# Second attention's keys made first, in one unsplit pass, and later projections moved into the attention slots, in a two-layer attention kernel on eight cores

## The chip, the cores and the metric

The kernel runs on all 8 cores of one Trainium2 chip. Each core takes one half (256 rows) of one of four sequences, so there is no traffic between cores. The metric is the device time of the slowest core in microseconds (us). Engines are named as in the profile: PE is TensorE (PEld its weight loads), DVE is VectorE, ACT is ScalarE, POOL is GpSimd, SP is SyncE, which issues every DMA.

## The reference

The first layer is a transformer block with a self attention, a cross attention to an encoder and an MLP. The second layer attends once more to the same encoder, with one head of 512. All tensors are float32; H = 512, 16 heads of 32, 512 rows of x and of the encoder per sequence.

```python
ln_out = layernorm(hidden_states, ln1_s, ln1_b)
q, k, v = jnp.split(ln_out @ w_qkv + b_qkv, 3, axis=-1)
x = hidden_states + merge_heads(attention(split_heads(q), split_heads(k), split_heads(v), ltor_mask)) @ w_ao + b_ao
q = layernorm(x, ln2_s, ln2_b) @ w_q + b_q
k, v = jnp.split(encoder_states @ w_kv + b_kv, 2, axis=-1)
x = x + merge_heads(attention(split_heads(q), split_heads(k), split_heads(v), cross_mask)) @ w_co + b_co
x = x + gelu(layernorm(x, ln3_s, ln3_b) @ w1 + b1) @ w2 + b2
# second layer, with its own weights
probs = softmax((x @ w_q.T) @ (encoder_states @ w_k.T).T / sqrt(512))
x = x + alpha * (probs @ (encoder_states @ w_v.T)) @ w_o.T
```

## The kernel before, in words

**Numbers in two parts.** A projection's operands are split into a rounded part (HI, type fp32r) and its rest (LO). A product of two split operands is three passes, HI x HI, LO x HI and HI x LO (`PASSES`), over four chunks of 128 input features. These twelve matmuls are `PIECES`; one "piece" below is one of them, 128 x 512 or 128 x 256 columns.

**Weights.** Twenty blocks of 512 x 512 and the encoder come through three staging buffers (`staged`, loaded by SP, 1 MB each). One engine rounds a block into one of three slots of the ring `w` (`round_block`, `round_chunk`), another subtracts to get the rest (`rest_of_block` on POOL, `rest_of_chunk` on DVE). SP refills a staging buffer when the rests of the block in it are made (`w_lo`). POOL, ACT and DVE work through lists written out by hand, strictly in order.

**Start.** x's four row tiles are loaded, normalised on DVE, turned on PE (`turn_x(0)`, 16 transposes), scaled and rounded on ACT, and the rest is made on DVE. Then PE makes self_k (48 pieces), self_q (48 of 256 columns) and three of four row tiles of self_v (36).

**An attention** is eight slots; a slot takes four heads of 128 rows. PE makes the scores of slot n (`scores_of_four`), which wait until DVE has taken all of slot n-1; then it turns the probabilities of slot n-1 in two halves, multiplies those of slot n-2 with the values (`contexts`), and puts a filling after each half (`fill`). DVE applies the mask (`apply_mask`, L631) and takes the minimum (`add_away`, L642), four of each per slot; ACT does the exponentials and copies the turned probabilities. The filling of the first attention is the last tile of self_v and all of cross_k (`FILLED`), of the second the last tile of cross_v and all of last_k, the second layer's keys. A finished key product is rounded by ACT and its rest made by DVE at the head of a slot (`take_filled`), before DVE's masks.

**Between and behind the attentions** stand the output projection (`out_of`), the residual, the next normalisation, `turn_x`, and products that cover this chain on PE: three tiles of cross_v (36 pieces) and all of cross_q (48) after the first attention, all of last_v (48) after the second. Then comes the MLP (`hidden`, L1017, and `add_hidden`, L1028), and the second layer.

**PSUM** has eight banks; `BANKS` says which bank a product takes, and `free_work_bank` makes PE wait until the product before it in that bank is taken (`ready`). A core's own rows stand first in x.

Of the kernel before, what the change touches and what calls it, by code (L numbers as in the profile page):

```python
# [15 lines left out]
F32 = mybir.dt.float32  # L16
# [4 lines left out]
CORES = 8  # L21
P = 128
# [18 lines left out]
BLOCKS = ["self_k", "self_q", "self_v", "enc", "cross_k", "self_out", "cross_v", "cross_q", "last_k", "cross_out",  # L41
          "last_v", "w1_0", "w2_0", "w1_1", "w2_1", "w1_2", "w2_2", "w1_3", "w2_3", "last_q", "last_out"]
ENC = BLOCKS.index("enc")
WEIGHTS = [n for n in BLOCKS if n != "enc"]
W_SLOTS = 3
STAGES = 3


POOL_BOTH = ("cross_v", "cross_q", "cross_out", "last_v", "w1_0")
# [8 lines left out]
PRODUCTS = {"self_k": G, "self_q": G, "self_v": KT, "cross_k": G, "self_out": QT, "cross_v": KT - 1, "cross_q": G,  # L58
            "cross_v_end": 1, "last_k": G, "cross_out": QT, "last_v": KT,
            "hidden": M, "last_q": G, "last_ctx": C, "last_out": len(OUT_PARTS)}  # L60
FIRST = {name: sum(list(PRODUCTS.values())[:n]) for n, name in enumerate(PRODUCTS)}
LAST = {name: FIRST[name] + count - 1 for name, count in PRODUCTS.items()}

ROUNDED = sorted(o for name in ("self_k", "self_q", "cross_k", "cross_q", "last_k", "last_v", "hidden",
                                "last_q", "last_ctx")
                 for o in range(FIRST[name], LAST[name] + 1))
# [14 lines left out]
FILLED = {"self": (("self_v", KT - 1, 0, 1), ("cross_k", 0, 1, 1), ("cross_k", 1, 2, 2), ("cross_k", 2, 4, 2),  # L81
                   ("cross_k", 3, 6, 2)),
          "cross": (("cross_v", KT - 1, 0, 1), ("last_k", 0, 1, 1), ("last_k", 1, 2, 2), ("last_k", 2, 4, 2),
                    ("last_k", 3, 6, 2))}


CONTEXTS_AFTER = {"cross_v": [(SELF, n) for n in range(QUADS - 1)], "cross_out": [(CROSS, 0), (CROSS, 1)],
                  "last_v": [(CROSS, n) for n in range(2, QUADS - 1)]}
# [4 lines left out]
BIAS_AFTER = ["self_out", "last_k", "w1_1"]  # L93
# [8 lines left out]
BANKS = {"self_k": (6, 7, 0, 1), "self_q": (2, 3, 4, 5), "self_v": (6, 7, 6, 7), "cross_k": (7,) * G, "self_out": (0, 1),  # L102
         "cross_v": (7, 6, 0), "cross_q": (1, 2, 3, 4), "cross_v_end": (7,), "last_k": (7,) * G,
         "cross_out": (0, 1), "last_v": (7, 6, 7, 6), "hidden": (6, 7) * (M // 2), "last_q": (6, 7, 6, 7),
         "last_ctx": (6, 7, 6, 7), "last_out": (6, 7, 6)}
BANK = [bank for name in PRODUCTS for bank in BANKS[name]]
# [8 lines left out]
def number(name, i):  # L115

    apart = PRODUCTS.get(f"{name}_start", 0)
    if i < apart:
        return FIRST[f"{name}_start"]
    return FIRST[name] + i - apart if i - apart < PRODUCTS[name] else FIRST[f"{name}_end"]  # L120
# [6 lines left out]

def ready_upto(o):

    return o + 1  # L130


def ring_slot(n):
    return (n if n < ENC else n - 1) % W_SLOTS

# [6 lines left out]
def build(nc, a, out):  # L142
    with ExitStack() as ctx:
# [13 lines left out]
        keys_at = -(-nc.sbuf_base // ALIGN) * ALIGN  # L157
        keys.append(sb("keys1", [P, G, 2, S], F32R))

        xT1 = nc.alloc_sbuf_tensor_at("xT1", [P, 2, C, S], F32R, offset=keys_at)  # L160
        queries = sb("queries", [P, G, 2, R], F32R)
        values = sb("values", [P, KT, H])
# [48 lines left out]

        staged_in = [sem(f"staged_in{i}") for i in range(STAGES)]
        cols_in, ident_set, zeroed, eps_set = sem("cols_in"), sem("ident_set"), sem("zeroed"), sem("eps_set")
# [22 lines left out]
        def used(n):  # L236

            name = BLOCKS[n]
            if name.startswith("w1"):
                return made, FIRST["hidden"] + G * (int(name[-1]) + 1)  # L240
# [4 lines left out]
        def before_in_slot(n):  # L245

            if n == ENC:
                return None
# [14 lines left out]
        def filled(which, n):  # L263

            for name, g, first, slots in FILLED[attention_name(which)]:
                if n == first + slots:
                    return name, g
# [868 lines left out]
```

## Time and profile before

| | |
|---|---|
| median of 3 runs | 281.37 us (281.34 to 282.43) |
| the profiled execution | 282.45 us |
| its span, slowest core (5) | 280.6 us |
| spans of the other cores | 274.1 to 279.9 us |
| busy, core 5: PE / DVE / ACT / POOL | 86% / 67% / 57% / 41% |
| chain that ended last: PE / DVE / ACT / issue | 59% / 19% / 10% / 8% |
| bytes moved | 26.3 MB, 94 GB/s over the span |

The span runs from the first to the last instruction of a core; the profiled execution's time is 1.85 us longer, which lies around it. All stretches below are of core 5 unless another core is named, in us from the span's start.

### The profile page before, as it was taken

To read this page: it belongs to the slowest core of one execution; us is meant where nothing else is said; L and a number is where in the kernel's file an instruction comes from. 1 tells how busy PE (TensorE), PEld (TensorE's weight loads), DVE (VectorE), ACT (ScalarE), POOL (GpSimd) and SP (SyncE) were. 2 spreads that over 40 slices of the span, in tenths; PEclk is the share of its full clock that TensorE was granted. 3 is DMA by queue.
4 is the path that set the end of the run, shared out by engine and by line. 5 is a ranking of instruction groups with operands and counts; after the bars stand their busy time and mean duration, and the time that the engine had idled before them with its cause. 6 is when DMAs were issued, how large, how long until landed. Compare 5 with 4: busy or idle time off the path is not lost.

```text
span 280.6 us, 5192 instructions; the slowest of 8 cores (274.1 to 280.6 us)
## 1 busy us (share of the span) xinstructions
PE 241.2 (86%) x1912; PEld 197.1 (70%) x1912; DVE 189.4 (67%) x425; ACT 160.2 (57%) x357; POOL 114.5 (41%) x168
## 2 busy tenths in 40 slices
PE   0199996979796989986979797898798999999996
PEld 0277984756575777784767565786697898979795
DVE  1889558788878824857788989626879659642332
ACT  2290863687858581634688887846344656472320
POOL 0199699931010148095602911191045504080000
PEclk9999999799979799999899999999999999999999
DMA  6956864443000010413230040004008483000002
GB/s 93 367 180 189 280 243 153 149 98 128 2 2 0 25 54 2 151 23 128 47 140 4 0 152 2 4 0 151 0 2 298 159 293 134 18 0 0 2 0 75
DMA packets 5207, 26.30 MB, mean 94 GB/s; under 512 B 704, under 2 KB 960, under 8 KB 2496
## 3 DMA queue, kind: packets, MB, share of 16 engines
q1 hardware_dynamic: 5184, 25.98, 28.0%
q8 instruction: 15, 0.25, 0.4%
q14 instruction: 8, 0.07, 0.1%
HBM read 25.46 MB, written 0.52 MB: 93 GB/s over the span
## 4 chain that ended last, share of the span: by engine, by line
PE 59%; DVE 19%; ACT 10%; issue 8%; DMA 2%; SPq 0%; DVEq 0%; ACTq 0%
PE ps L851 11%; PE ps L837 10%; PE ps L1017 7%; PE ps L1028 7%; PE ps L904 6%; DVE ps L631 5%; PE ps L893 4%; ACT tile L429 4%; PE ps L925 3%; DVE tile L642 3%; DVE w L707 2%; DMA xr<-in_x 2%; PE ps L1068 2%; ACT pT L440 2%; PE ps L1080 2%
## 5 line engine op out<-in xcount | busy, mean ns | idle before, releaser
L278 POOL TENSOR_TENSOR w<-staged,w 128x256 fp32r<-128x256 f32 x100 | 79.0, 825 | 60.4 <-ACT w L385 49.0
L429 ACT ACTIVATE tile<-tile,least 128x512 f32<-128x512 f32 x64 | 45.9, 717 | 16.3 <-DVE least L642 16.3
L631 DVE SCALAR_TENSOR_TENSOR ps<-ps,mask 128x512 f32<-128x512 f32 x64 | 42.9, 694 | 6.8 <-PE ps L893 6.8
L440 ACT ACTIVATE pT<-ps 128x512 f32<-128x512 f32 x64 | 36.4, 593 | 18.5 <-PE ps L904 18.5
L642 DVE CUSTOM_DVE_ANT_0 tile<-ps,away 128x512 f32<-128x512 f32 x64 | 42.5, 682 | 0.0
L904 PE MATMUL ps<-ident,tile 128*128 128x128 f32 x256 | 37.2, 291 | 0.8 <-ACT pT L440 0.8
L904 PEld LDWEIGHTS ps<-ident,tile 128*128 128x128 f32 x256 | 31.1, 149 | 9.5 <-ACT tile L429 5.2
L303 POOL CAST queries<-scaled 128x128 fp32r<-128x128 f32 x14 | 4.1, 291 | 70.8 <-DVE scaled L665 70.8
L893 PE MATMUL ps<-keys,queries 32*128 32x512 f32 x192 | 16.9, 454 | 17.0 <-DVE least L642 15.9
L385 ACT ACTIVATE w<-staged 128x512 fp32r<-128x512 f32 x52 | 28.4, 620 | 5.2 <-PE ps L1028 2.5
L837 PE MATMUL ps<-enc,w 128*128 128x512 f32 x96 | 30.4, 433 | 0.0
L1017 PEld LDWEIGHTS ps<-xT,w 128*128 128x128 f32 x192 | 24.8, 191 | 4.5 <-DVE keys L589 1.8
L1017 PE MATMUL ps<-xT,w 128*128 128x256 f32 x192 | 25.6, 284 | 2.5 <-DVE keys L589 1.4
L707 DVE TENSOR_TENSOR w<-staged,w 128x512 fp32r<-128x512 f32 x30 | 24.3, 852 | 4.2 <-ACT w L385 4.1
L893 PEld LDWEIGHTS ps<-keys,queries 32*128 32x128 f32 x192 | 9.3, 198 | 23.4 <-issue 21.7
L1028 PE MATMUL ps<-w,hT 128*128 128x512 f32 x96 | 24.4, 393 | 0.0
L851 PE MATMUL ps<-w,enc 128*128 128x512 f32 x96 | 23.6, 394 | 0.7 <-DVE keys L589 0.7
L851 PEld LDWEIGHTS ps<-w,enc 128*128 128x128 f32 x96 | 17.7, 188 | 5.1 <-DVE keys L589 1.1
L1028 PEld LDWEIGHTS ps<-w,hT 128*128 128x128 f32 x96 | 17.1, 189 | 2.9
L837 PEld LDWEIGHTS ps<-enc,w 128*128 128x128 f32 x96 | 17.7, 208 | 1.9
L524 ACT ACTIVATE gel<-ps,cols 128x256 f32<-128x256 f32 x16 | 7.5, 471 | 19.5 <-PE ps L1017 17.9
L837 PE MATMUL ps<-xT,w 128*128 128x256 f32 x144 | 18.0, 284 | 0.2 <-issue 0.2
(84 smaller groups left out, 363.0 us busy)
## 6 DMA issues: line engine op xcount, KB each, us to landing
staged<-in_weights SPq DMA_DIRECT2D x20, 1024.0 KB, 5.4
staged<-in_enc SPq DMA_DIRECT2D x1, 1024.0 KB, 7.7
bias_out<-in_rows SPq DMA_DIRECT2D x3, 256.0 KB, 6.9
xr<-in_x SPq DMA_DIRECT2D x2, 256.0 KB, 5.1
xh<-in_x SPq DMA_DIRECT2D x2, 256.0 KB, 6.8
bias_v<-in_rows SPq DMA_DIRECT2D x2, 256.0 KB, 10.6
mask<-in_mask_self SPq DMA_DIRECT2D x1, 512.0 KB, 8.6
mask<-in_mask_cross SPq DMA_DIRECT2D x1, 512.0 KB, 3.1
```

Of the source, the lines that this page charges most:

```text
L278: last = pool.tensor_tensor(block_part(n, LO)[:, c, first:first + PIECE], staged[:, n % STAGES, c, first:first + PIECE], block_part(n, HI) ...
L429: act.activation(tile[:, u % TILES], tile[:, u % TILES], ACT.Exp, scale=-1.0, bias=least[:, u % TILES:u % TILES + 1], accum_out=rowsum[:, ...
L440: act.activation(pT[:, n % 2, j], turn_bank(u).rearrange("p (k q) -> p k q", k=KT), ACT.Copy)\
L631: dve.scalar_tensor_tensor(score_bank(u) if j < KEPT else tile[:, u % TILES], score_bank(u), -float(HD) ** -0.5, mask[:, t], ALU.mult, ALU ...
L642: dve.tensor_tensor_reduce(out=tile[:, u % TILES], in0=score_bank(u) if j < KEPT else tile[:, u % TILES], in1=away[:, t], scale=1.0, scala ...
L707: dve.tensor_tensor(block_part(n, LO)[:, c], staged[:, n % STAGES, c], block_part(n, HI)[:, c].bitcast(F32), ALU.subtract).then_inc(w_lo[n ...
L837: mm = pe.matmul(work_bank(o)[:, 0:n], w[:, ring_slot(blk), hl, c, g * P:(g + 1) * P], moving[:, r, c, :], start=(i == 0), stop=(i == len( ...
L851: mm = pe.matmul(work_bank(o), stationary(hl, c, t), w[:, ring_slot(blk), r, c, :], start=(i == 0), stop=(i == len(PIECES) - 1))
L893: mm = pe.matmul(score_bank(j), queries[rows, g, of_q, t * P:(t + 1) * P], keys[which][rows, g, of_k, :], start=(i == 0), stop=(i == len(P ...
L904: mm = pe.transpose(turn_bank(u)[:, k * P:(k + 1) * P], tile[:, u % TILES, k * P:(k + 1) * P], ident[:])
L1017: mm = pe.matmul(work_bank(o)[:, 0:R], w[:, ring_slot(blk), hl, c, m % G * P:(m % G + 1) * P], xT2[:, r, c, :], start=(i == 0), stop=(i == ...
L1028: mm = pe.matmul(mlp_bank(t), hT[:, m % HIDDEN, hl, t * P:(t + 1) * P], w[:, ring_slot(blk), r, k, :], start=(m == 0 and (hl, r) == PASSES ...
```

## The change: what it does

**cross_k comes first.** The encoder and cross_k's weights are loaded in four chunks each, between the tiles of x, into two staging buffers. PE multiplies them as they stand, in float32, without any split: 16 matmuls of 512 columns instead of 48 pieces (`whole_keys`). Twelve of them stand before `turn_x(0)`, four behind it. The encoder is still split for its later uses, chunk by chunk (`round_enc` on ACT, the rest on POOL). The loads of self_q and self_v, until now among the first, wait until the 16 matmuls are done, since these read the staging buffers.

**Fillings.** Two tables, `SELF_FILL` and `CROSS_FILL`, say which pieces stand in which half slot. The first attention takes three tiles of self_v and all of cross_v (84 pieces, 60 before), the second three quarters of cross_q, half of last_k and half of last_v (36 pieces of 256 columns and 48 of 512; 60 of 512 before). So before the first attention one tile of self_v stands instead of three; between the attentions half of last_k (24 pieces) and a quarter of cross_q (12); behind the second half of last_v (24).

**Own buffers.** `values` is doubled, xT1 no longer shares memory with the second key buffer, and last_k and last_v are no longer rounded by ACT and rested by DVE straight from PSUM: ACT copies each product to one new buffer `raw` (`copy_out`), and POOL makes both parts from there (`cut_copy`). The next copy waits until POOL has cut the one before.

```diff
-BLOCKS = ["self_k", "self_q", "self_v", "enc", "cross_k", "self_out", "cross_v", "cross_q", "last_k", "cross_out",
+BLOCKS = ["enc", "cross_k", "self_k", "self_q", "self_v", "self_out", "cross_v", "cross_q", "last_k", "cross_out",
...
-FILLED = {"self": (("self_v", KT - 1, 0, 1), ("cross_k", 0, 1, 1), ("cross_k", 1, 2, 2), ("cross_k", 2, 4, 2),
...
+SELF_FILL = {(0, 0): [("self_v", 1, 0, 12)], (0, 1): [("self_v", 2, 0, 12)],
+             (1, 0): [("self_v", 3, 0, 6)], (1, 1): [("self_v", 3, 6, 12)],
+             (2, 0): [("cross_v", 0, 0, 3)], (2, 1): [("cross_v", 0, 3, 6)],
...
+CROSS_FILL = {(0, 0): [("cross_q", 1, 0, 12)], (0, 1): [("cross_q", 2, 0, 12)],
+              (1, 0): [("cross_q", 3, 0, 12)], (1, 1): [("last_k", 2, 0, 6)],
...
+            def cut_copy(name, i):
+                n = copied_upto(number(name, i))
+                pool.wait_ge(copied, n)
+                hi, lo = (keys[SELF][:, i, HI], keys[SELF][:, i, LO]) if name == "last_k" else (xT1[:, HI, i], xT1[:, LO, i])
+                pool.tensor_copy(hi, raw[:]).then_inc(cut_hi, 1)
+                pool.wait_ge(cut_hi, n)
+                pool.tensor_tensor(lo, raw[:], hi.bitcast(F32), ALU.subtract).then_inc(cut_lo, 1)
...
+                    if n - STAGES <= WHOLE:
+
+                        sp.wait_ge(made, number("cross_k", G - 1) + 1)
...
+            def copy_out(name, i):
+                o = number(name, i)
+                act.wait_ge(made, o + 1)
+                if copied_upto(o) > 1:
+
+                    act.wait_ge(cut_lo, copied_upto(o) - 1)
+                act.activation(raw[:], work_bank(o), ACT.Copy).then_inc(copied, 1)
...
+            def whole_keys(c):
+
+
+                pe.wait_ge(enc_in[c], 16)
+                pe.wait_ge(whole_in[c], 16)
+                for g in range(G):
+                    mm = pe.matmul(work_bank(number("cross_k", g)), staged[:, WHOLE, c, g * P:(g + 1) * P],
+                                   staged[:, ENC, c, :], start=(c == 0), stop=(c == C - 1))
+                    if c == C - 1:
+                        mm.then_inc(made, 1)
+
+            for c in range(C - 1):
+                whole_keys(c)
             turn_x(0)
+            whole_keys(C - 1)
```

**The order of instructions, at the start.** PE's list before, up to the first slot's filling (`w` is the ring, `xT` the turned x, `xh` the normalised x):

```order
L874 MATMUL ps<-ident,xh_50 128x128 x16
L981 MATMUL ps<-xT_49,w 128x512 x48
L837 MATMUL ps<-xT_49,w 128x256 x48
L851 MATMUL ps<-w,xT_49 128x512 x36
L893 MATMUL ps<-keys,queries 128x512 x12
L851 MATMUL ps<-w,xT_49 128x512 x12
```

PE's list now, up to the same place:

```order
L1057 MATMUL ps<-staged 128x512 x12
L944 MATMUL ps<-ident,xh_49 128x128 x16
L1057 MATMUL ps<-staged 128x512 x4
L1074 MATMUL ps<-xT,w 128x512 x48
L907 MATMUL ps<-xT,w 128x256 x48
L921 MATMUL ps<-w,xT 128x512 x12
L966 MATMUL ps<-keys,queries 128x512 x12
L921 MATMUL ps<-w,xT 128x512 x24
```

Sixteen float32 matmuls stand around the turning of x, and 24 pieces of self_v have gone behind the first scores. SP's list before, from its first DMA:

```order
L336 DMA xr<-in_x 128x512 x2
L336 DMA xh_50<-in_x 128x512 x2
L330 DMA staged<-in_weights 128x2048
L338 DMA cols<-in_columns 128x57
L330 DMA staged<-in_weights 128x2048 x2
L341 DMA bias_v<-in_rows 128x512
L330 DMA staged<-in_enc 128x2048
```

SP's list now, from the last chunk of the encoder; ahead of it stand three pairs of chunks of 256 KB and the four tiles of x:

```order
L392 DMA staged<-in_enc 128x512
L393 DMA staged<-in_weights 128x512
L386 DMA staged<-in_weights 128x2048
L407 DMA cols<-in_columns 128x57
L408 DMA bias_v<-in_rows 128x512
L409 DMA mask<-in_mask_self 128x1024
L410 DMA bias_out<-in_rows 128x512
L386 DMA staged<-in_weights 128x2048 x7
```

The first whole block is self_k, as before; self_q is the first of the seven in the last row, and waits for the sixteen matmuls.

**Between the attentions.** PE's list before, from the filling of the output projection to the second attention's second group (`w,queries` is the output projection, `xh` rows are the turning):

```order
L851 MATMUL ps<-w,enc 128x512 x6
L851 MATMUL ps<-w,queries 128x512 x3
L851 MATMUL ps<-w,enc 128x512 x12
L874 MATMUL ps<-ident,xh_54 128x128 x8
L851 MATMUL ps<-w,enc 128x512 x18
L837 MATMUL ps<-xT_56,w 128x256 x48
L893 MATMUL ps<-keys,queries 128x512 x12
L851 MATMUL ps<-w,enc 128x512 x12
```

PE's list now, at the same place:

```order
L907 MATMUL ps<-enc,w 128x512 x6
L921 MATMUL ps<-w,queries 128x512 x3
L907 MATMUL ps<-enc,w 128x512 x12
L944 MATMUL ps<-ident,xh_53 128x128 x8
L907 MATMUL ps<-enc,w 128x512 x6
L907 MATMUL ps<-xT_55,w 128x256 x12
L966 MATMUL ps<-keys,queries 128x512 x12
L907 MATMUL ps<-xT_55,w 128x256 x24
```

Behind the turning stand 6 pieces and a quarter of cross_q instead of 18 pieces and all of it; two quarters of cross_q now follow the first scores.

**Behind the second attention.** PE's list before, from the last part of the output projection to the MLP:

```order
L851 MATMUL ps<-w,queries 128x512 x3
L851 MATMUL ps<-w,enc 128x512 x24
L874 MATMUL ps<-ident,xh_54 128x128 x8
L851 MATMUL ps<-w,enc 128x512 x18
L1017 MATMUL ps<-xT_56,w 128x256 x36
```

PE's list now:

```order
L921 MATMUL ps<-w,queries 128x512 x3
L921 MATMUL ps<-w,enc 128x512 x12
L944 MATMUL ps<-ident,xh_53 128x128 x8
L921 MATMUL ps<-w,enc 128x512 x6
L1105 MATMUL ps<-xT_55,w 128x256 x36
```

Twelve pieces of last_v before the turning and twelve behind it have gone.

## Rows read from the trace of the kernel before

**Rows 1.** Spans and mean granted PE clock of cores: one row.
```profile
core 0: 274.1 us, clock 1.000
```

**Rows 2.** Windows of three stages: length, busy time of five engines, clock, DMA share, GB/s.
```profile
0.00:12.60 12.60, 0.00 (x0) 0.00 (x0) 5.31 (x15) 3.27 (x5) 0.70 (x6) 1.00 0.81 219
12.60:42.80 30.20, 29.62 (x152) 24.52 (x152) 21.19 (x28) 17.86 (x32) 27.75 (x33) 1.00 0.67 222
42.80:110.50 67.70, 58.68 (x580) 44.63 (x580) 49.28 (x128) 45.91 (x111) 28.04 (x48) 0.92 0.20 64
```

**Rows 3.** Timeline of the start: start, duration, engine, line, operands, idle before.
```profile
0.74 0.85 SPq L336 DMA_DIRECT2D xr<-in_x  x2
...
7.64 0.69 DVE L560 BATCH_NORM_STATS2 stats<-xr 128x6 f32<-128x512 f32 x1 [2.42 <-DMA xr<-in_x]
...
12.63 3.62 PE L874 MATMUL ps<-ident,xh 128*128 128x128 f32 x16 [12.63 <-DVE xh L571]
```

**Rows 4.** DMA issues: count, size, median us to landing.
```profile
staged<-in_weights SPq DMA_DIRECT2D x20, 1024.0 KB, 5.4
```

**Rows 5.** The chain that ended last: start, length, engine and line, count.
```profile
28.90 5.75 PE ps L837 x48
34.66 8.19 PE ps L851 x36
...
53.84 0.88 PE ps L904 x8
...
65.14 1.01 PE ps L925 x32
```

**Rows 6.** Timeline of DVE at the start.
```profile
12.40 1.42 DVE L702 CAST w<-staged 128x512 fp32r<-128x512 f32 x4
...
22.60 0.95 DVE L702 CAST w<-staged 128x512 fp32r<-128x512 f32 x1
23.58 1.11 DVE L707 TENSOR_TENSOR w<-staged,w 128x512 fp32r<-128x512 f32 x1
```

**Rows 7.** Timeline of PE on core 0, six of the sixteen groups of scores.
```profile
42.48 0.97 PE L893 MATMUL ps<-keys,queries 32*128 32x512 f32 x12
...
61.26 0.97 PE L893 MATMUL ps<-keys,queries 32*128 32x512 f32 x12 [1.07 <-DVE least L642]
...
67.34 0.97 PE L893 MATMUL ps<-keys,queries 32*128 32x512 f32 x12 [0.57 <-DVE least L642]
...
74.52 0.97 PE L893 MATMUL ps<-keys,queries 32*128 32x512 f32 x12 [1.64 <-DVE least L642]
...
87.78 0.97 PE L893 MATMUL ps<-keys,queries 32*128 32x512 f32 x12 [1.66 <-DVE least L642]
...
121.03 0.97 PE L893 MATMUL ps<-keys,queries 32*128 32x512 f32 x12 [1.08 <-DVE queries L591]
```

**Rows 8.** Timeline of PE on core 5, the last scores of the first attention.
```profile
91.24 1.65 PE L893 MATMUL ps<-keys,queries 32*128 32x512 f32 x12 [2.21 <-DVE least L642]
```

**Rows 9.** Windows of core 5, two short stretches.
```profile
8.00:11.00 3.00, 0.00 (x0) 0.00 (x0) 2.60 (x9) 0.96 (x2) 0.00 (x0) 1.00 1.08 408
...
91.20:94.70 3.50, 3.46 (x22) 2.48 (x23) 2.33 (x6) 1.70 (x6) 0.75 (x2) 0.51 0.03 7
```

**Rows 10.** Timeline between the attentions, PE and DVE.
```profile
113.92 1.11 PE L874 MATMUL ps<-ident,xh 128*128 128x128 f32 x8 [0.66 <-DVE xh L571]
...
118.02 0.43 DVE L583 TENSOR_TENSOR xT<-full,xT 128x256 fp32r<-128x256 f32 x1 [0.15 <-ACT xT L401]
...
119.81 1.38 DVE L621 TENSOR_SCALAR away<-mask 128x512 f32<-128x512 f32 x2
...
126.00 0.98 PE L893 MATMUL ps<-keys,queries 32*128 32x512 f32 x12 [1.08 <-DVE queries L591]
```

**Rows 11.** Timeline behind the second attention.
```profile
193.24 1.00 DVE L571 TENSOR_SCALAR xh<-xr,mv,rstd 128x512 f32<-128x512 f32 x2
...
202.98 4.74 PE L1017 MATMUL ps<-xT,w 128*128 128x256 f32 x36 [1.41 <-DVE keys L589]
```

More of the change, by code:

```diff
@@ L55, with products @@
 OUT_PARTS = ((0, 0, H), (1, 0, H // 2), (1, H // 2, H))
[L58 to L66, printed above, removed]
+BANKS = {("self_out", 0): 0, ("self_out", 1): 1, ("cross_out", 0): 0, ("cross_out", 1): 1}
+SEQUENCE = []
+def products(name, first, *banks):
+    for i, bank in enumerate(banks):
+        SEQUENCE.append((name, first + i))
+        BANKS[name, first + i] = bank
+products("cross_k", 0, 6, 7, 0, 1)
+products("self_k", 0, 2, 3, 4, 5)
+products("self_q", 0, 6, 7, 0, 1)
+products("self_v", 0, 4, 7, 6, 7)
+products("cross_v", 0, 7, 7, 7, 7)
+products("self_out", 0, 0, 1)
+products("last_k", 0, 7, 6)
+products("cross_q", 0, 0, 6, 7, 6)
+products("last_k", 2, 7, 7)
+products("last_v", 0, 7, 7)
+products("cross_out", 0, 0, 1)
+products("last_v", 2, 7, 6)
+products("hidden", 0, *(6, 7) * (M // 2))
+products("last_q", 0, 6, 7, 6, 7)
+products("last_ctx", 0, 6, 7, 6, 7)
+products("last_out", 0, 6, 7, 6)
+NUMBER = {product: o for o, product in enumerate(SEQUENCE)}
+COPIED = [o for o, (name, _) in enumerate(SEQUENCE) if name in ("last_k", "last_v")]
+FINISHED = [o for o in range(len(SEQUENCE)) if o not in COPIED]
+ROUNDED = [o for o, (name, _) in enumerate(SEQUENCE)
+           if name in ("cross_k", "self_k", "self_q", "cross_q", "hidden", "last_q", "last_ctx")]
 COLUMNS = ["ln1_s", "ln1_b", "self_k", "self_q", "ln2_s", "ln2_b", "cross_k", "cross_q", "ln3_s", "ln3_b", "b1", "alpha"]
@@ L99 @@
 TABLE_LOADS = 7
[L102 to L106, printed above, removed]
+BANK = [BANKS[product] for product in SEQUENCE]
 BEFORE = [max((i for i in range(o) if BANK[i] == BANK[o]), default=None) for o in range(len(BANK))]
@@ new lines, in _ @@
+            add_bias(0)
+            both("cross_v")
+            both("cross_q")
+            for n in range(5):
+                cut_contexts(SELF, n)
+            round_block(BLOCKS.index("last_k"))
+            cut_contexts(SELF, 5)
+            rest_of_block(BLOCKS.index("last_k"))
+            cut_contexts(SELF, 6)
+            add_bias(1)
+            cut_copy("last_k", 0)
+            cut_copy("last_k", 1)
+            both("cross_out")
+            both("last_v")
+            cut_contexts(CROSS, 0)
@@ L684, in attention @@
                     add_away(which, n, 3)
+                    if which == CROSS and n < 2:
+                        rest_of_queries("cross_q", n + 2)
                     if n >= 2:
```

308 lines of the change are left out of this document (161 added, 147 removed).

## The prediction

> **What bounds the kernel now.** I read the spans and clocks of the cores first, then windows by stage, then the chain of waits and the timelines at the places where the lists of instructions change. No engine is full in every stage, so each stage has its own limit. PE is idle for the first 12.6 us, busy 29.6 of the 30.2 us up to the first scores at 42.8, and 58.7 of 67.7 in the first attention with its output [rows 2]. From 202.98 the MLP and the second layer run to 280.6; the change moves nothing there but Pool's last two cuts, and I leave those 77.7 us as they are.
>
> Within an attention the limit is a loop. On core 0, which ran at full clock throughout [rows 1], the scores of one slot follow those of the slot before by 6.08 us (61.26 to 67.34), and PE has waited 0.57 for DVE; where a key product has been finished in the slot before, the step is 7.18 us and the wait 1.64 (67.34 to 74.52) [rows 7]. The 1.1 us is the rounding on Scalar and the rest on DVE ahead of DVE's masks. Core 5 takes 83.2 us from first to second attention's scores, 42.8 to 126.00 [rows 2, 10], and core 0 78.55 (42.48 to 121.03) [rows 7]; on core 5 the granted clock fell to 0.51, that is from 2.4 towards 1.2 GHz, for about 3.4 us behind an idle PE of 2.21 us [rows 8, 9].
>
> **The start.** Added: 16 float32 products of 512 columns. No such product is in the trace. A turning is one float32 instruction of 128 columns: eight take 0.88 us, 0.11 each, so 0.435 for 512 columns. The contexts are float32 products; the list has 16 per slot and the trace 32 records, two each, in 1.01 us [rows 5]. So one whole product is estimated at 2 x 0.435 = 0.87 us, 16 at 13.9. The contexts stand four side by side in the array; perfectly overlapped they would make one of 512 columns 4 x 4 x 1.01/16 = 1.01 us (16.2 in all), not overlapped at all 0.25 (4.0 in all). I take 0.87, the nearer kind of row, and keep 0.25 and 1.01. Against it, 48 pieces at 8.19/36 = 0.2275 [rows 5], 10.9 us, leave the attention.
>
> When: the first half megabyte of loads (x's first two tiles) had landed when DVE took the second tile at 7.64 [rows 3]; now these bytes are the first chunks of encoder and cross_k, so PE starts at about 7.6. Its first 16 turnings took 3.62 us, 1.9 more than the 0.11 each of later; the granted clock row says 1.00 there [rows 2, 3], so I only carry over the loss. Twelve products: 10.4 + 1.9, to 19.9. The turning now finds PE fast: 1.8, to 21.7. Four products: 3.5, to 25.2. Later chunks land in time: from 8 to 11 us the loads ran at 408 GB/s [rows 9], which brings 3 MB by about 14. Then self_k 10.9 to 36.1, no longer paced by DVE; self_q 5.75 to 41.9; one tile of self_v, 12 pieces, 2.7, to 44.6; DVE adds its bias, 0.7, and the first scores stand at 45.3. Before: 42.8. **Start: +2.5 us.**
>
> What hides the later load of self_q: it is issued at 25.2 and takes 5.4 [rows 4], to 30.6; DVE splits a chunk in 0.95 + 1.11 = 2.06 beside a busy Pool, a rounding in 0.36 beside an idle one [rows 6]. PE needs the last chunk at 37.2; with Pool busy throughout it is ready at 38.8. So the wait is between 0 and 1.6; I take 0, as Pool is between two blocks then. Queued behind this load on SP are self_v, self_out, cross_v and so on, each wanted 10 us later. Lower bound of the start: products at 0.25 leave it to the loads and to x's split, about -3; upper: 1.01 each and the full wait, +2.5 + 2.3 + 1.6 = +6.4.
>
> **First attention.** Slot 0 carries 24 pieces: 0.97 + 5.5 = 6.45 us on PE. Slots 1 to 3 stay at 6.1. Slots 4 to 6 carry 12 instead of 6; a slot with 6 keeps PE 6.08 - 0.57 = 5.5 [rows 7], so 5.5 + 1.4 = 6.9, and PE becomes their limit. Sum of the seven steps 45.4 us; on core 0 they took 42.48 to 87.78, 45.3 [rows 7]. So the heavier filling costs what the vanished rounding of cross_k gives. At the tail the last rounding (0.6) goes: **-0.5**. The bias of cross_v on DVE lies beside the scores.
>
> **Clock.** Core 5 loses 83.2 - 78.55 = 4.7 us to core 0 from the first to the second attention's scores, and 280.6 - 274.1 = 6.5 in all [rows 1]. The idle of over 2 us in slot 0 is filled with pieces now, and slots 4 to 6 have no idle; the other slots keep theirs. I take not quite half of the 6.5 back: **-3**, bounds 0 and -6.5.
>
> **Between the attentions.** The chain residual, statistics, normalise, turning stays. Behind the turning, the last chunk of x's rest was made by 118.4 [rows 10] but PE went on with cross_v and four quarters of cross_q, and the scores stood at 126.00. Now only a quarter follows. Pool now adds the bias and cuts the first copy during these four subtractions of 256 columns; beside a busy Pool 512 columns take 1.11 [rows 6], 0.56 for 256 against 0.43 here, so +0.5 in all: last rest at 118.9. DVE makes `away`, 1.38 [rows 10], say 1.7 beside Pool, to 120.6, then the rest of the first queries, about 0.5: scores at 121.1. **-4.9**, bounds -5.7 (Pool disturbs nothing) and -3.5 (it doubles them). Scalar's second copy needs Pool's first cut, about 2 us behind the bias; it ends before the queries are made.
>
> **Second attention.** Slot 0 gains one rest of queries, +0.5; slots 3, 5 and 6 carry 12 pieces (6.9); the key rounding that cost 1.1 goes from DVE, and Scalar's four copies of 0.6 stand off DVE's path. Steps of 6.6, 6.1, 6.1, 6.9, 6.1, 6.9, 6.9 make 45.6, against 45.3 for the seven of the first attention [rows 7], which has the same pattern of key roundings before; the tail gives 0.6 back. I count **0**. Its bounds: +2.4 if the four copies land on the loop, -2 if the 12-piece slots stay at 6.1.
>
> **Behind it.** x is normalised by 194.2 [rows 11]. The turning waited for six pieces of last_v and for a bank; now it starts at 193.9 and ends at 195.0. Between the attentions the turning ended at 115.0 and the last chunk's rest 3.4 later [rows 10]; with Pool's disturbance 4.0, and the MLP's first product stands at about 199.0 instead of 202.98 [rows 11]: **-4.0**, bounds -4.5 and -2 (Scalar's last copy, which frees the bank, late).
>
> **Sum.** 2.5 - 0.5 - 3 - 4.9 + 0 - 4.0 = -9.9. The profiled execution took 282.45 and so would take 272.55; the median of runs, 281.37, lies 1.1 below it, so I forecast 271.5 us.
>
> **A rule on loads.** From 8 to 11 us, when blocks of 1 MB were loaded, the trace has 408 GB/s [rows 9], and my sum lets twelve loads of a quarter megabyte overlap as well as those. The Trainium skill (DMA: Bandwidth & Descriptors, "Measured (HBM→SBUF, 128 partitions, SWDGE, issued from GpSimd)") says to batch into loads of at least 1 MiB. By its figures one of 256 KB alone would take about 2.6 us (an estimate of that page's fit), so twelve in a row 31 us, and the sum would be near that of rival 3. What the trace has of that size is x: its first two loads, half a megabyte, had landed 6.9 us after the first issue, 0.74 to 7.64 [rows 3], and nothing there tells whether their size or the start was slow.
>
> **Rivals.**
> (1) The clock still falls as often: no 3 us back, 274.5. For it: most slots keep an idle of 0.5 us. Against: the long idles are those that the pieces fill.
> (2) The copies through the one buffer reach the loop of the second attention: +2.4, 273.9. For it: each copy stands before the turned probabilities on Scalar, and PE's next turning waits for those. Against: DVE no longer waits for Scalar.
> (3) The quarter-megabyte loads hold PE up. If they move at half the 219 GB/s of the first 12.6 us [rows 2], the third pair lands at 25.8 instead of 12; then third chunk to 29.3, turning to 31.1, last chunk to 34.6 instead of 25.2: +9.4, and the time is 280.9, no change.
> (4) The other side: a float32 product costs four turnings, 1.74 us per 512 columns. Then 16 take 27.8, the keys are made at 39.1, +13.9: 285.4, slower. It decides from 9.9/16 above my price, at 1.49 us a product. Against it: the contexts, four abreast, would then need at least 4 x 0.435 = 1.74 us and took 1.01 [rows 5].
> The Trainium skill (TensorE: Matmul & The Clock Gate, "Terms") says that the transpose mode is four times faster for float32, which is this rival; the row on the contexts disagrees with it.
>
> **How the numbers follow.** Forecast 0.62; rival 1 0.12; rival 2 0.08; rival 3 0.06; rival 4 0.07; still better (cheap products, all the clock back, about 266) 0.05. A measurement of this kernel can tell about 0.5%, 1.4 us. Faster: the forecast, rivals 1 and 2 and the better case, 0.87, less 0.01 for several terms of the forecast at their upper bounds; same 0.05, most of rival 3; slower 0.09, rival 4 and the rest. The range 265 to 280 leaves out rivals 3 and 4 and half of the better case.
>
> **What would show it.** Right: whole-key products of 0.8 to 1.0 us each from about 7.6, ready at about 25; first scores at about 45; the step from first to second attention's scores near 75; MLP's first product some 9 us earlier. Wrong: gaps in PE before the turning (rival 3), products of 1.7 (rival 4), PE waiting for self_q's rests beyond 38, or for `copied` in the slots (rival 2).

## The result, and the profile after

The changed kernel takes 280.04 us in the median of 20 runs; the kernel before, run beside it, 282.76. The ratio is 0.9932, interval 0.9905 to 0.9959: faster by 0.7%, where 3.5% was forecast. (In some executions part of the cores run most of their span at a granted clock of 0.81; ratios leave these out, and where every execution has such cores, the other cores are quoted, unless that clock is the subject.)

The profiled execution took 280.06 us, 2.4 less than that of before. Its slowest core is core 4, that of before core 5; the spans of these two, cut at the same events:

| stretch (us) | before, core 5 | after, core 4 | difference | forecast |
|---|---|---|---|---|
| start to first scores | 42.8 | 50.5 | +7.7 | +2.5 |
| to first scores of the second attention | 83.2 | 73.1 | -10.1 | -8.4 |
| to its last scores | 46.4 | 49.3 | +2.9 | 0 |
| to the MLP's first product | 30.6 | 26.2 | -4.4 | -4.0 |
| to the end | 77.6 | 79.2 | +1.6 | 0 |

(The forecast's 3 us of clock stand in the second row.) So two stretches gave what was forecast and more, and three took it back. First the cores: span and mean granted clock, which answer to [rows 1].

```profile
core 4: 278.3 us, clock 0.975
core 5: 273.9 us, clock 0.969
```

No core reaches 1.000; core 0, which did before, is at 0.968. The windows of core 4 by stage answer to [rows 2, 9]: length, busy time of PE, its weight loads, DVE, ACT and POOL, the granted clock, DMA share and GB/s.

```profile
0.00:9.07 9.07, 0.00 (x0) 0.03 (x1) 0.06 (x1) 2.11 (x3) 2.10 (x8) 1.00 0.65 72
9.07:50.50 41.43, 38.79 (x159) 25.55 (x159) 25.81 (x44) 19.67 (x34) 21.15 (x26) 1.00 0.73 238
50.50:113.20 62.70, 59.92 (x605) 46.03 (x606) 49.94 (x130) 43.77 (x107) 34.12 (x57) 1.00 0.24 85
124.50:127.90 3.40, 3.40 (x20) 3.40 (x17) 1.90 (x4) 0.44 (x2) 3.40 (x7) 0.50 0.02 5
131.30:134.70 3.40, 3.08 (x19) 2.40 (x20) 1.95 (x6) 1.46 (x5) 0.71 (x2) 0.50 0.53 137
158.60:162.00 3.40, 3.40 (x43) 2.92 (x40) 3.32 (x8) 1.99 (x5) 3.40 (x6) 0.50 0.03 5
199.60:203.00 3.40, 3.40 (x19) 3.40 (x18) 1.78 (x5) 0.47 (x1) 2.11 (x2) 0.50 0.02 5
```

The loads move 72 GB/s ahead of PE's first product (before: 219 ahead of its first turning). The first attention runs at clock 1.00 to its end. The four stretches at 0.50, that is 1.2 instead of 2.4 GHz, lie in the second attention (three) and at the start of the MLP.

The start on core 4, the timeline of PE, which answers to [rows 3] and, for its products, to [rows 5]:

```profile
9.07 6.74 PE L1057 MATMUL ps<-staged 128*128 128x512 f32 x8 [9.07 <-DMA staged<-in_weights]
16.08 7.18 PE L1057 MATMUL ps<-staged 128*128 128x512 f32 x16 [0.26 <-DMA staged<-in_weights]
23.10 1.91 PE L944 MATMUL ps<-ident,xh 128*128 128x128 f32 x16
24.84 3.60 PE L1057 MATMUL ps<-staged 128*128 128x512 f32 x8
29.95 11.18 PE L1074 MATMUL ps<-xT,w 128*128 128x512 f32 x48 [1.51 <-ACT full L465]
...
50.49 0.98 PE L966 MATMUL ps<-keys,queries 32*128 32x512 f32 x12 [0.86 <-DVE values L687]
```

A whole product is two records: 8 records, four products, take 3.60 us at the end, but 6.74 at the beginning. Ahead of self_k PE waits 1.51 us for ScalarE; why, the chain of waits of this core says at its beginning (start, length, what; L393 issues a chunk of the key weights, here the second, L396 a tile of x):

```profile
3.05 3.69 SPq L393
6.79 1.27 SPq L396
8.10 1.95 SPq L396
...
14.04 11.08 DMA cols<-in_columns
25.14 0.79 ACT full L465
```

SyncE's queue itself stood 3.69 us in one issue and 3.22 in the next two, so the columns, issued last of the start's loads that anyone needs early, landed at 25.1 us, with PE's turnings already made. Before, they were the sixth load of SyncE and issued by 3.5 us. The first pair of chunks was issued by 1.6 us on core 4 as on core 5, so that PE began 2.1 us later on core 4 lies in the landing and not in these issues. On core 5 of the same execution SyncE hardly stood (1.41 us at most):

```profile
6.96 12.52 PE L1057 MATMUL ps<-staged 128*128 128x512 f32 x24 [6.96 <-DMA staged<-in_weights]
...
24.85 11.16 PE L1074 MATMUL ps<-xT,w 128*128 128x512 f32 x48 [0.19 <-ACT full L465]
...
45.37 0.96 PE L966 MATMUL ps<-keys,queries 32*128 32x512 f32 x12 [0.86 <-DVE values L687]
```

There the first scores stand at 45.37. Over the eight cores they come at 45.4 to 50.5 us; before, at 41.3 to 43.4.

Between the attentions and in the first slot of the second, PE of core 4, against [rows 8, 10]:

```profile
116.22 1.11 PE L944 MATMUL ps<-ident,xh 128*128 128x128 f32 x8 [0.65 <-DVE xh L652]
...
119.57 0.62 PE L907 MATMUL ps<-xT,w 128*128 128x256 f32 x3 [0.62 <-DVE xT L664]
120.35 0.62 PE L907 MATMUL ps<-xT,w 128*128 128x256 f32 x3 [0.17 <-DVE xT L664]
121.77 0.74 PE L907 MATMUL ps<-xT,w 128*128 128x256 f32 x4 [0.79 <-DVE xT L664]
123.60 0.97 PE L966 MATMUL ps<-keys,queries 32*128 32x512 f32 x12 [1.08 <-DVE queries L672]
124.50 4.62 PE L907 MATMUL ps<-xT,w 128*128 128x256 f32 x24
131.62 1.65 PE L966 MATMUL ps<-keys,queries 32*128 32x512 f32 x12 [2.51 <-DVE least L719]
```

Five short waits, 3.3 us in all, then 24 pieces in 4.62 us at the lower clock where 3.1 would do, then 2.51 us of waiting and scores at the lower clock again. Last, the way into the MLP, against [rows 11]:

```profile
199.12 6.08 PE L1105 MATMUL ps<-xT,w 128*128 128x256 f32 x36 [2.01 <-ACT raw L495]
```

The first hidden product waits 2.01 us for the copy of last_v 3 and then runs at the lower clock, 6.08 us where [rows 11] has 4.74.

### The profile page after: what moved, and what is told of

The parts are those of the page before. It is cut to its first block, busy times and chain, and to the rows that moved or that the text cites. A ratio compares the mean times of both kernels' runs of the same rounds, so it can differ in the third digit from the quotient of the medians.

```text
span 278.3 us, 5169 instructions; the slowest of 8 cores (273.9 to 278.3 us)
## 1 busy us (share of the span) xinstructions
PE 245.4 (88%) x1896; PEld 194.6 (70%) x1896; DVE 184.3 (66%) x417; ACT 156.1 (56%) x349; POOL 124.8 (45%) x180
## 4 chain that ended last, share of the span: by engine, by line
PE 64%; DVE 17%; issue 6%; SPq 5%; DMA 4%; ACT 4%; DVEq 0%
PE ps L921 12%; PE ps L1105 8%; PE ps L907 8%; PE ps L1116 7%; PE ps L977 7%; PE ps L966 6%; DVE ps L708 4%; PE ps L1074 4%; DMA cols<-in_columns 4%; PE ps L999 4%; DVE tile L719 3%; PE ps L1161 2%; PE ps L1173 2%; PE ps L1140 2%; SPq L393 2%
## 5 line engine op out<-in xcount | busy, mean ns | idle before, releaser
L293 POOL TENSOR_TENSOR w<-staged,w 128x256 fp32r<-128x256 f32 x92 | 71.0, 814 | 38.1 <-ACT w L452 36.5
L977 PE MATMUL ps<-ident,tile 128*128 128x128 f32 x256 | 36.0, 284 | 1.8 <-ACT pT L515 1.8
L977 PEld LDWEIGHTS ps<-ident,tile 128*128 128x128 f32 x256 | 29.9, 146 | 9.6 <-ACT tile L504 6.1
L1105 PE MATMUL ps<-xT,w 128*128 128x256 f32 x192 | 26.9, 295 | 3.3 <-ACT raw L495 2.0
L1105 PEld LDWEIGHTS ps<-xT,w 128*128 128x128 f32 x192 | 26.2, 202 | 5.2 <-ACT raw L495 2.4
L452 ACT ACTIVATE w<-staged 128x512 fp32r<-128x512 f32 x44 | 24.1, 620 | 9.0 <-DMA staged<-in_weights 4.7
L783 DVE TENSOR_TENSOR w<-staged,w 128x512 fp32r<-128x512 f32 x30 | 23.3, 824 | 4.2 <-ACT w L452 4.1
L921 PE MATMUL ps<-w,enc 128*128 128x512 f32 x96 | 26.1, 405 | 0.0
L1057 PE MATMUL ps<-staged 128*128 128x512 f32 x32 | 17.5, 705 | 9.3 <-DMA staged<-in_weights 9.3
L907 PE MATMUL ps<-xT,w 128*128 128x256 f32 x144 | 20.8, 301 | 1.8 <-DVE xT L664 1.6
L907 PEld LDWEIGHTS ps<-xT,w 128*128 128x128 f32 x144 | 19.4, 206 | 3.3 <-DVE xT L664 2.2
L1057 PEld LDWEIGHTS ps<-staged 128*128 128x128 f32 x32 | 6.8, 225 | 18.5 <-issue 17.1
```

The source lines that it names most:

```text
L293: last = pool.tensor_tensor(block_part(n, LO)[:, c, first:first + PIECE], staged[:, n % STAGES, c, first:first + PIECE], block_part(n, HI) ...
L907: mm = pe.matmul(work_bank(o)[:, 0:n], w[:, ring_slot(blk), hl, c, g * P:(g + 1) * P], moving[:, r, c, :], start=(i == 0), stop=(i == len( ...
L921: mm = pe.matmul(work_bank(o), stationary(hl, c, t), w[:, ring_slot(blk), r, c, :], start=(i == 0), stop=(i == len(PIECES) - 1))
L977: mm = pe.transpose(turn_bank(u)[:, k * P:(k + 1) * P], tile[:, u % TILES, k * P:(k + 1) * P], ident[:])
L1057: mm = pe.matmul(work_bank(number("cross_k", g)), staged[:, WHOLE, c, g * P:(g + 1) * P], staged[:, ENC, c, :], start=(c == 0), stop=(c == ...
L1105: mm = pe.matmul(work_bank(o)[:, 0:R], w[:, ring_slot(blk), hl, c, m % G * P:(m % G + 1) * P], xT2[:, r, c, :], start=(i == 0), stop=(i == ...
```

## The experiments

Where a ratio stands it is to the kernel before on the same chip.

**The reservation.** The change also makes a reservation at the bottom of SBUF smaller. Edit on the kernel before:

```diff
-    nc = bacc.Bacc("TRN2", target_bir_lowering=False, num_devices=CORES)
+    nc = bacc.Bacc("TRN2", target_bir_lowering=False, num_devices=CORES, dynamic_dma_scratch_size=1024)
```

> The kernel before with only the smaller reservation at the bottom of SBUF (1,024 bytes instead of the default). Theory 'reservation' (it is what holds SyncE's issues up in the changed kernel's first 16 us): issues of 3 to 4 us appear among the first nine, where the kernel before has 0.43 us each, first scores come 3 to 5 us later than its 41 to 43 us, ratio about 1.015. Theory 'loads' (the eight quarter-megabyte loads with their 2 KB rows do it): no such issue, first scores at 41 to 43 us, ratio 1.00 within 0.5%.

First scores at 41.4 to 43.4 us over the cores, two loads of SyncE issued in 1.70 us at the most, executions of 281.44 and 282.58 (the kernel before beside it: 281.25 and 281.93). So the reservation alone does nothing to the start; that leaves the loads.

**The columns first.** One line moved ahead of the first pair.

> The changed kernel with the load of the columns (28 KB) issued first instead of behind self_k. Theory 'columns on the path': ScalarE's wait of 2.76 us for them goes, TensorE's 1.51 us ahead of self_k goes, first scores 1.5 us earlier on the slowest core, time about 278.5 against the changed kernel's 280.0. Rival: the block self_k landed at 24.9 us and its rounding and rests are as late, so the wait only changes its name: 280.0.

Every execution has cores at 0.81, so no time can be given. On cores 2 and 3, which stayed above it, ScalarE no longer waits for the columns, and PE's wait ahead of self_k is 0.18 us, on core 2 with SyncE still standing 3.2 us:

```profile
25.91 11.18 PE L1074 MATMUL ps<-xT,w 128*128 128x512 f32 x48 [0.18 <-ACT full L465]
```

On both the first scores come at 46.4 us, 39.0 and 39.4 behind the first product. In the changed kernel this distance is 41.4 on core 4 and 38.4 on core 5. Core 4's wait of 1.5 us was the columns'.

**Whole blocks.**

```diff
+            def load_whole():
+                sp.dma_start(staged[:, ENC], a["enc"]).then_inc(enc_in[0], 16)
+                sp.dma_start(staged[:, WHOLE], a["weights"][WEIGHTS.index("cross_k")]).then_inc(whole_in[0], 16)
...
-            load_pair(0)
-            load_x(0)
...
-            load_pair(3)
+            load_whole()
+            for t in range(KT):
+                load_x(t)
```

> The changed kernel with the encoder and the key weights loaded as one megabyte each (8 KB rows) ahead of x, instead of eight quarters between the parts of x; the keys are still one float32 product each. Theory 'small rows' (2 KB rows of many loads at once are what is slow): SyncE's issues stay at 0.43 us, TensorE begins at about 11 us, later than the 7.2 to 9.1 us of the changed kernel, but runs its first 12 products without a stop to about 22, first scores about 46 to 47 us on every core, time about 277. Theory 'bytes' (3 MB ahead of the first turning take what they take): both blocks land no earlier than 15 us, first scores at 50 us or later, time 280 to 283.

The first window of core 4 of this kernel:

```profile
0.00:7.00 7.00, 0.00 (x0) 0.00 (x0) 0.06 (x1) 1.49 (x2) 0.70 (x6) 1.00 0.69 185
```

and its PE:

```profile
11.22 13.41 PE L1052 MATMUL ps<-staged 128*128 128x512 f32 x24 [11.22 <-DMA staged<-in_weights]
...
50.52 0.97 PE L961 MATMUL ps<-keys,queries 32*128 32x512 f32 x12 [0.86 <-DVE values L682]
```

The first 7 us move 185 GB/s, where the changed kernel's core 4 moved 69, and SyncE stands no longer than 1.75 us for two loads. Over the cores it is 171 to 229 GB/s here; in the changed kernel 64 to 85 on six cores, but 179 and 152 on cores 5 and 6, whose loads are just as small. So small loads can be slow and need not be, and since x also moved behind the blocks, rows and order are not told apart. PE has to wait for both megabytes, until 10.5 to 12.2 us, and the first scores come at 48.5 to 51.7; two executions took 279.86 and 282.2. What larger loads gain they give back by coming whole. Each theory had half.

**Halves.** The columns first, and the encoder, the key weights and x in half megabytes.

> The changed kernel with the columns first and with the encoder, the key weights and x loaded in halves of half a megabyte (rows of 4 KB, six loads) instead of quarters (rows of 2 KB, twelve loads). Theory 'small rows': SyncE's issues no longer stop for 3 to 4 us, the first 7 us move 110 to 180 GB/s instead of 69, the first pair lands by about 8.5 us on every core and TensorE then runs through, first scores 39 us later, at 47 to 47.5 on every core; time 277.5. Rival 'bytes': the half pair is one megabyte where the quarter pair was half of one, lands at 10 us or later, and the first scores come at 49 us as with whole blocks; time 279 to 280.

Ratio 0.993, interval 0.9892 to 0.9967, the same as the changed kernel's. PE begins between 8.3 and 11.6 us, first scores at 46.6 to 51.1. The rival was right on the time (the median is 279.61); on five cores, though, PE began before 10 us. In these three kernels, wherever PE ran through without the columns' wait, the first scores stand 38 to 40 us behind its first product: the start is now PE's, and its beginning is set by what lands first.

**TensorE at work before the first product.** The columns first, and:

```diff
+            for _ in range(44):
+                pe.transpose(ps[:, 3, 0:P], ident[:], ident[:])
             for c in range(C - 1):
                 whole_keys(c)
```

> The changed kernel with the columns loaded first and 44 small transposes of the identity on TensorE ahead of the first product of the keys, while it has nothing to do; their results are not read. Theory 'cold engine' (the first 8 records of the keys took 0.84 us each and the later ones 0.449, because TensorE had done nothing ahead of them): the first 8 take 3.6 us, first scores 36 us behind the first product instead of 39, so at 43 to 45 us; time 276 to 277 if the slowest core is that of the latest start. Rival 'landing' (the pieces of the encoder and of the key weights land no faster than the slow records eat them): TensorE waits for the second and third pair instead, and the first scores stay at 46 us or later; time 278.5.

PE and the windows of core 0:

```profile
1.53 7.50 PE L1063 MATMUL ps<-ident 128*128 128x128 f32 x44 [1.53 <-POOL ident L325]
8.90 3.67 PE L1057 MATMUL ps<-staged 128*128 128x512 f32 x8
```

```profile
14.00:21.00 7.00, 7.00 (x14) 2.83 (x13) 3.16 (x10) 2.86 (x5) 2.98 (x5) 0.81 0.93 296
...
45.00:105.00 60.00, 59.14 (x510) 45.72 (x510) 46.71 (x116) 39.74 (x96) 29.68 (x48) 0.81 0.19 71
```

The cold engine is shown: the first 8 records take 3.67 us instead of 6.74. But the time is 291.86, ratio 1.0362 (1.0255 to 1.0468): each of the four executions has most of its cores at 0.81, the profiled one all eight, and from first to second attention's scores it takes 80 us instead of 73. Neither theory had that. The rival holds in part: behind the first pair PE waits again, on the core with the latest loads 2.30 us.

**All three together.** The columns, these transposes, those of the next experiment, and 9 in the empty slot.

> The columns first, the transposes ahead of the first product, those between the attentions, and 9 more in the slot of the second attention that has no filling (after which the granted clock fell at about 158 us on most cores). If the three theories hold and their gains add, first scores at 44 to 45 us instead of 45 to 50.5 (-4), second attention 46 us instead of 49 (-3): time 272 to 274. If clock and landing are the rivals' instead, 278 to 280.

Six executions, all with cores at 0.81, 290.98 in the median, where 272 to 274 was expected. In the profiled one cores 0 and 1 did not fall to it, and on core 0, whose loads came early, PE's start reads

```profile
8.87 10.46 PE L1069 MATMUL ps<-staged 128*128 128x512 f32 x24
...
45.23 0.97 PE L974 MATMUL ps<-keys,queries 32*128 32x512 f32 x12 [0.86 <-DVE values L689]
```

36.4 us from first product to first scores, 2.6 less than the 39 of a cold engine. On core 1 the second pair landed late, PE waited 3.49 us for it, and the scores stood at 49.94: there the rival 'landing' holds.

**Gaps between the attentions.** On the changed kernel:

```diff
+STAY = {2: 5, 5: 2, 8: 7}
+STAY_END = 9
...
+                    if name == "cross_q" and g == 0:
+                        stay_busy(STAY.get(i, 0))
...
             project("cross_q", 0, xT2, R)
+            stay_busy(STAY_END)
             attention(CROSS)
```

> The changed kernel with 23 small transposes whose results nobody reads, in the gaps that TensorE has between the attentions: 14 between the first pieces of cross_q 0, where it waits for the rests of x, and 9 ahead of the first scores of the second attention. Theory 'clock' (the two long slots of the second attention are TensorE at its lower clock, after these gaps): granted clock 1.00 to 140 us, the first two slots 6.1 to 6.6 us instead of 8.0 to 8.7 and 7.0 to 8.5, second attention 46.5 us instead of 48.7 to 50.1, time 276.5 to 277.5 against the changed kernel's 280.0. Rival 'slot' (they are long because cross_q 1 and 2 are made, rounded and cut inside them, whatever the clock): first two slots as long as before, time 280.0 or up to 0.5 more for the added transposes.

PE of core 5, and its windows:

```profile
120.22 0.97 PE L974 MATMUL ps<-keys,queries 32*128 32x512 f32 x12
121.12 3.14 PE L915 MATMUL ps<-xT,w 128*128 128x256 f32 x24
127.02 0.97 PE L974 MATMUL ps<-keys,queries 32*128 32x512 f32 x12 [2.76 <-DVE least L721]
```

```profile
110.00:140.00 30.00, 25.41 (x220) 20.35 (x218) 26.01 (x62) 19.04 (x45) 22.55 (x31) 1.00 0.16 48
140.00:165.00 25.00, 23.04 (x258) 17.69 (x255) 19.98 (x53) 19.37 (x50) 16.10 (x25) 0.93 0.23 83
```

The 24 pieces take 3.14 us, the first slot 6.8 on every core, the second 6.1 on four of them; the second attention takes 47.1 to 48.2 us instead of 48.7 to 50.1. Ratio 0.9867 (0.9784 to 0.9951), median 278.63, where 276.5 to 277.5 was expected: the clock still falls behind the slot without filling on seven cores, and in the second slot on four. Theory 'clock' holds; 'slot' does not.

**And the empty slot.** That, the columns first, and, where slot 4 has no filling:

```diff
+                if which == CROSS and (n, part) == (4, 1):
+                    pe.wait_ge(copied, copied_upto(number("last_k", G - 1)))
+                    for _ in range(9):
+                        pe.transpose(ps[:, 7, 0:P], ident[:], ident[:])
```

> The columns first and the transposes between the attentions, as measured apart, with 9 more transposes in the slot of the second attention that has no filling; none ahead of the first product. Theory 'clock': granted clock 1.00 from 140 to 165 us too, the slot behind the empty one 6.83 us instead of 8.4, second attention 46.0 to 46.7 us (from 47.1 to 48.2 with the transposes between the attentions alone, and 48.7 to 50.1 in the changed kernel), no wait for the columns; time about 276 against the changed kernel's 280.0. Rival: the fall at that place has another cause than the empty slot and comes later by a slot; second attention 47.1 to 48.2 and time 277 to 278.

276.67 us, ratio 0.9772 (0.9721 to 0.9822). The slot behind the empty one takes 6.82 to 6.85 us on all eight cores. The second attention takes 45.6 us on four cores and 46.7 on the others, and that is the gain: the first scores still come at 46.6 to 50.0 us, the latest on core 6, where PE now waits 0.73 and 1.71 us for the second and third pair. Core 4, whose PE stands here, was at 1.000 throughout:

```profile
120.27 0.97 PE L974 MATMUL ps<-keys,queries 32*128 32x512 f32 x12
...
152.16 0.97 PE L974 MATMUL ps<-keys,queries 32*128 32x512 f32 x12 [0.97 <-DVE least L721]
...
159.00 0.98 PE L974 MATMUL ps<-keys,queries 32*128 32x512 f32 x12
...
165.84 0.97 PE L974 MATMUL ps<-keys,queries 32*128 32x512 f32 x12
```

**The bank ahead of the MLP.** On the changed kernel:

```diff
-products("hidden", 0, *(6, 7) * (M // 2))
+products("hidden", 0, *(7, 6) * (M // 2))
```

> The changed kernel with the two banks of the hidden products swapped, so that hidden 0 no longer needs the bank of last_v 3, whose copy waits for GpSimd's cut of last_v 2. Theory 'bank': TensorE's wait of 2.01 us for the copy becomes one of at most 0.6 us for the rests of x, the MLP's first product comes 1.5 us earlier counted from the last scores (24.7 instead of 26.2 us); if the granted clock then stays at 1.00 too, its first 36 records take 4.74 instead of 6.08 us, another 1.3. Time 277.2 to 278.5. Rival: ScalarE's queue holds the same copy ahead of the first GELU, and the wait comes back behind hidden 0 in full: 280.0.

Core 2, at a mean clock of 0.975:

```profile
201.73 1.70 PE L1105 MATMUL ps<-xT,w 128*128 128x256 f32 x12 [1.54 <-DVE hT L837]
...
209.69 1.70 PE L1105 MATMUL ps<-xT,w 128*128 128x256 f32 x12 [2.04 <-DVE hT L837]
```

The MLP begins 24.0 us behind the last scores instead of 26.2, and still the end comes 105.1 us behind them, where the changed kernel has 105.3. Here too every execution has cores at 0.81. The rival had the result right, but not the place: it is DVE that is late next, not ScalarE.

**Work off VectorE.** The banks swapped, and GpSimd cuts the last two chunks of w2_0, on top of the 276.67 us kernel.

> The same, with the hidden products' banks swapped and with the rests of the last two chunks of w2_0 cut by GpSimd behind its last copy instead of by VectorE. Theory 'VectorE holds the first hidden products' (with the banks swapped alone TensorE began 2.1 us earlier behind the second attention and waited 1.54 and 2.04 us for VectorE's hT instead): those waits shrink by VectorE's two cuts of 0.68 to 0.85 us and more, and from the last scores of the second attention to the end it takes 1.5 to 2.5 us less than in the kernel sent beside this one. Rival: GpSimd's cuts beside VectorE slow VectorE by as much and delay w1_1; no difference.

275.57 us, ratio 0.9747 (0.9709 to 0.9784), the best of all. From the last scores to the end it takes 104.6 us on cores whose clock falls at the MLP, against 105.3, and 103.9 on the others, as much as in the kernel beside it. So the gain is 0.7 at most, and the rival is nearer: PE's two waits for DVE became one of 1.35 to 1.96 us, but on core 1 it then waits 0.46 us for the rest of w1_1, which GpSimd makes behind its new work. The kernel's lead over the one beside it (0.9747 against 0.9772) lies within the intervals. DVE of core 5, where a cast beside GpSimd took 1.36 us (as it did with the banks swapped alone) and 0.29 once GpSimd had done:

```profile
197.22 1.36 DVE L847 CAST hT<-gel 128x256 fp32r<-128x256 f32 x1
...
211.85 0.29 DVE L847 CAST hT<-gel 128x256 fp32r<-128x256 f32 x1 [0.24 <-ACT gel L617]
```

**The changed kernel again**, beside the kernels of 276.67 and 275.57 us.

> The changed kernel itself, on the same chip and in the same rounds as the two above, so that they can be compared with it: 280.0, ratio 0.993 to the kernel before.

279.62 us, ratio 0.9888 (0.9823 to 0.9954), first scores at 45.9 to 50.0.

**A later warming.** The kernel of 275.57 us with 18 transposes behind the first quarter of the encoder.

> The kernel of the experiment before with 18 small transposes ahead of the first product of the keys, started by the first quarter of the encoder (which landed at 4 to 6 us) and not at 1.5 us, where 44 of them brought the granted clock to 0.81 for more than 100 us on most cores. Theory 'early start' (the fall to 0.81 comes of TensorE working without a stop from 1.5 us on, and this start is near the one without them): clock 1.00 after the start, first 8 records of the keys 3.7 to 4.5 us instead of 6.7, first scores 36.5 to 38 us behind the first product instead of 39, time 273 to 274 against 275.6. Rival 'warm engine' (it comes of the transposes wherever they stand): granted clock 0.81 from about 10 us on, first attention 80 us instead of 73, time 286 to 291.

279.54 us, on a chip where the kernel before takes 285.08; ratio 0.9822 (0.9765 to 0.9879). PE and windows of core 3:

```profile
9.09 3.67 PE L1077 MATMUL ps<-staged 128*128 128x512 f32 x8 [0.88 <-DMA staged<-in_weights]
14.80 3.67 PE L1077 MATMUL ps<-staged 128*128 128x512 f32 x8 [2.04 <-DMA staged<-in_weights]
```

```profile
28.00:45.00 17.00, 16.66 (x80) 13.84 (x79) 15.44 (x23) 9.33 (x17) 11.57 (x13) 0.89 0.67 235
45.00:105.00 60.00, 56.35 (x566) 43.41 (x566) 50.53 (x130) 43.71 (x108) 32.01 (x54) 0.99 0.26 93
```

Between the theories: the clock comes back to 1.00 before the first attention is far, but not before it has cost the start what the warm engine gained, and on core 3 a warm PE waits for every pair.

## Why the prediction was wrong, step by step

**The start, +2.5, is the step that failed:** it was +7.7. Its price for a product was right: 0.87 forecast, 0.90 measured (3.60 us for four), so rival 4 falls. The rule of the Trainium skill (TensorE: Matmul & The Clock Gate, "Terms"), by which the transpose mode is four times faster for float32, is not borne out here, if the turnings run in that mode: one of 128 columns at 1.91/16 = 0.12 us makes 0.48 for 512, about half of a whole product. Three terms were too small, two of them on landing. "PE starts at about 7.6": 7.0 on core 5, 9.07 on core 4. The carried loss of 1.9 on the first products was 3.1 (6.74 less 3.60), as PE ran at about half its rate for 6.74 us and not for 3.62: with 0.26 of waiting, the turning began 14.0 us behind the first product (9.07 to 23.10) instead of 12.3. "Later chunks land in time": the chunks nearly did, but the columns did not, +1.5, and no term stood for them. 1.5 + 1.7 + 1.5 and some 0.5 of small change make the 5.2 by which core 4 missed 45.3. Core 5 stood at 45.37, so the sum described a core whose loads come early, and the slowest core sets the time. Rival 3 named slow loads and put 9.4 on them as gaps in PE before the turning. Such a gap was only 0.26; the loads cost core 4 about 3.3 in all (1.5 + 0.26 + 1.5), and the slow first products 1.2 more than was carried over. The Trainium skill (DMA: Bandwidth & Descriptors, "Measured (HBM→SBUF, 128 partitions, SWDGE, issued from GpSimd)") says to batch into loads of a megabyte. The windows of core 4 agree on the rate, 185 against 69 GB/s, those of core 5 less, 227 against 179; and whole blocks gained no time, as PE then waited for the second of them.

**First attention and between: right.** The seven steps took 45.3 to 45.4 us on all cores (45.4 forecast), and from its last scores to the first of the second attention it is 27.7 us on most, where core 0 had 33.25 before: -5.5, forecast -0.5 and -4.9. All eight cores now take 73.0 to 73.4 us to the second attention's scores (before: 78.5 to 83.2), so the clock gave back all of 4.7 us here, where the forecast had 3 for the whole kernel.

**The clock is the other step that failed.** It says that idle was filled. It was, in the first attention. But the pieces of cross_v and cross_q that used to stand between the attentions were what kept PE at work while DVE cut x, on core 5 before in one run:

```profile
114.79 4.37 PE L851 MATMUL ps<-w,enc 128*128 128x512 f32 x18
119.00 5.91 PE L837 MATMUL ps<-xT,w 128*128 128x256 f32 x48
```

Moving them forward left five waits there, and the fall came behind these; with transposes in the same gaps it did not come there. In the second attention it costs 3.1 to 4.5 us: 45.6 us at full clock, 48.7 to 50.1 in the changed kernel. At the MLP it costs 1.3 (6.08 against 4.74). So core 4 loses 3.7 + 1.3 = 5.0 us to the clock where core 5 lost 6.5 before: 1.5 came back, not 3. Rival 1, that the clock still falls as often, was half right; its reason, the idles of 0.5 us in most slots, was not: on core 4 the falls came behind the five waits between the attentions and behind idles of 1.96 to 2.51 us.

**Second attention at 0 and the copies.** The steps came out as summed, 45.6 us at full clock, and rival 2, the copies on the loop, did not come. But the sum was set against the first attention's 45.3; the same seven steps of the second attention on core 0 before took 44.85 (121.03 to 165.88), so at full clock the step was +0.7 and not 0.

**Behind it, -4.0:** -4.4, with 2.01 us of waiting for the bank of the last copy in it. The 77.7 us "as they are" became 79.2: 1.3 of it is the lower clock behind that wait, the rest a longer wait for DVE's hT.

Of the 7.6 us that the sum missed (9.9 forecast, 2.3 measured on the slowest cores), the start makes 5.2, the clock 1.5 and the second attention 0.7.

What stays open: why, in one execution, SyncE's issues stand and the first loads land late on some cores and not on others.

## What to carry to other kernels

Work that is moved from a place where an engine waits takes that engine's cover with it: look at what is idle in the place it left as well as in the place it goes to, and at what clock the next stretch then runs. When a change puts the first loads on the path, sum the start for the core whose loads come last, and list each small load that somebody needs early (here 28 KB of columns). A wait that goes at the bound of one engine is worth only what the next engine's lateness leaves: the MLP began 2.2 us earlier and ended 0.2 earlier.

## What was not expected of the hardware

- Two waits of SyncE in its own issues, of 3.69 and 3.22 us on core 4, with eight loads in 2 KB rows mixed with x's; with whole blocks 1.75 at most on any core.
- PE's first 8 records took 0.84 us each and later ones 0.449, with a granted clock of 1.00 in the rows of both; after 44 transposes the first took 0.46.
- With these 44 transposes from 1.5 us on, the granted clock was 0.81 on all eight cores for the first attention; with 18 from 4.4 us on it fell to 0.81 in parts only. All ten executions of the two kernels with the 44 had cores at 0.81, one of ten of the kernel with halves on the same chip. They are not the only cause: on another chip the kernels with only the columns moved and with only the banks swapped had four or more cores at 0.81 in every execution. The Trainium skill (TensorE: Matmul & The Clock Gate, "Seeing it yourself") tells of a peak-current limit that takes a whole die to 13/16, 0.8125, of the clock. The value agrees; but cores 0 and 1 of the kernel with all transposes stayed at 1.00 (windows from 45 to 105 us) while cores 2 and 3 were at 0.81, so here it took cores in pairs.
- DVE's cast of 128x256 took 0.29 us alone and, in the kernel of 275.57 us, up to 1.36 beside GpSimd. The Trainium skill (GPSIMD Engine Reference, "1. Specifications") says that the two share their SBUF interfaces, and the rows agree.
